# A selective scan's inputs made by transposing scaled copies, and a new order of the work ahead of it

**Trace summary.** One profiled execution on the slowest core, in us unless ns is written; L12 is line 12 of the kernel. 1 busy time (PEld: TensorE's weight loads), 2 busy tenths in 40 slices (PEclk: granted clock), 3 DMA queues, 4 the chain that ended last, 5 costly groups with the idle time before them and its releaser, 6 DMA issues.

```text
span 462.5 us, 10452 instructions
## 1 busy us (share of the span) xinstructions
PE 416.9 (90%) x4240; PEld 288.9 (62%) x4251; DVE 288.6 (62%) x713; ACT 223.7 (48%) x428; POOL 131.4 (28%) x122
## 2 busy tenths in 40 slices
PE   3888998889998999779999999989999899999992
PEld 2445676457765848357788888754666546666662
DVE  5785976656666586766776666663456654444546
ACT  1325564745675267877776666012555542222220
POOL 5829642300133230007667557210000200000001
PEclk9899999999998999979999999998999999999998
DMA  7310000000000000212212210053000000000001
GB/s 182 74 24 1 3 4 2 1 3 3 4 2 0 1 1 1 52 57 69 67 71 68 69 68 35 2 169 104 3 1 4 4 0 1 0 0 2 0 1 45
DMA packets 16883, 13.87 MB, mean 30 GB/s; under 512 B 6548, under 2 KB 14133, under 8 KB 16837
## 3 DMA queue, kind: packets, MB, share of 16 engines
q1 hardware_dynamic: 15538, 12.51, 9.4%
q10 hardware_dynamic: 1299, 0.71, 0.5%
HBM read 12.64 MB, written 0.57 MB: 29 GB/s over the span
## 4 chain that ended last, share of the span: by engine, by line
PE 76%; DVE 12%; ACT 6%; issue 4%; DMA 1%; POOL 1%; ACTq 0%; POOLq 0%; DVEq 0%
PE PS L1780 9%; PE PS L1793 9%; PE PS L1869 6%; PE PS L1873 6%; PE PS L1432 6%; PE PS L1900 6%; PE PS L1378 5%; ACT att L637 3%; PE PS L1411 3%; PE PS L1449 3%; PE PS L1364 3%; PE PS L1496 2%; ACT outT L648 2%; PE PS L1611 2%; DVE XH L905 2%
## 5 line engine op out<-in xcount | busy, mean ns | idle before, releaser
L637 ACT ACTIVATE att<-PS 77x512 f32<-77x512 f32 (+1 forms) x96 | 51.7, 592 | 45.7 <-PE PS L1435 45.7
L942 DVE TENSOR_REDUCE mxp<-PS 128x4 f32<-128x308 f32 (+1 forms) x96 | 48.0, 537 | 33.4 <-PE PS L1411 33.4
L1257 DVE TENSOR_TENSOR_SCAN big<-big,PS 128x768 f32<-128x768 f32 x22 | 38.6, 1754 | 20.7 <-PE PS L1780 20.0
L500 POOL TENSOR_TENSOR rstd<-ve,neg_half 128x1 f32<-128x1 f32 x24 | 13.3, 554 | 120.0 <-DVE ve L1002 120.0
L868 ACT ACTIVATE kM<-PS 128x512 f32<-128x512 f32 x32 | 19.1, 597 | 55.5 <-PE PS L1869 55.5
L1317 DVE TENSOR_TENSOR big<-kM,PS 128x512 f32<-128x512 f32 x32 | 21.9, 688 | 27.3 <-PE PS L1873 26.0
L494 POOL TENSOR_TENSOR rstd<-ve,neg_half 128x4 f32<-128x4 f32 x6 | 6.2, 1032 | 105.2 <-DVE ve L898 105.2
L1793 PE MATMUL PS<-att,ident 128*128 128x512 f32 (+1 forms) x96 | 34.8, 488 | 0.0
L1869 PE MATMUL PS<-xT,V 128*128 128x512 f32 x64 | 33.0, 596 | 1.1 <-DVE xT L1305 0.8
L1873 PE MATMUL PS<-xT,V 128*128 128x512 f32 x64 | 32.7, 592 | 0.0
L1900 PEld LDWEIGHTS PS<-big 128*128 128x128 f32 x256 | 29.7, 192 | 3.3 <-issue 3.3
(11 more groups left out here) (358 smaller groups left out, 893.0 us busy)
## 6 DMA issues: line engine op xcount, KB each, us to landing
kM<-Cdram SPq DMA_DIRECT2D x6, 384.0 KB, 3.5
XH<-Cdram SPq DMA_DIRECT2D x5, 384.0 KB, 3.4
xT<-Cdram SPq DMA_DIRECT2D x5, 384.0 KB, 3.4
V<-in_L_ffn_Wg SPq DMA_DIRECT2D x1, 1024.0 KB, 5.6
V<-in_L_ffn_Wu SPq DMA_DIRECT2D x1, 1024.0 KB, 8.2
out_x<-X SPq DMA_DIRECT2D x2, 256.0 KB, 2.3
ctxN<-in_ctx ACTq DMA_DIRECT2D x1, 308.0 KB
X<-in_x SPq DMA_DIRECT2D x1, 256.0 KB, 3.5
```

The costliest lines, as they stand in the source:

```text
L637: A_(PT[0:nk, i % 2, g], bank4(at.bank("exp", i, g), nk), ACT.Exp, scale=at.scale)\
L942: V_.tensor_reduce(mxp[:, b % 3, g, 0:J], PS[:, at.bank("max", b, g), 0:J * nk].rearrange("p (j k) -> p j k", j=J), axis=AX.X, op=ALU.max) ...
L1257: V_.tensor_tensor_scan(hst[m % NHS], dA[m % NDA], dBu[m % NDB], 0.0, ALU.mult, ALU.add)\
```

**Starting point.**

| what | value |
|---|---|
| median of three runs | 461.68 us |
| profiled execution: its time, its span | 464.32 us, 462.5 us |
| mean granted TensorE clock | 0.977 |
| TensorE busy | 416.9 us (90%) |
| VectorE, ScalarE, GpSimd busy | 288.6, 223.7, 131.4 us |
| router's row turned to columns and read (start of L1169) | 169.81 us |
| both halves of du ready (end of L1242) | 199.27 and 201.14 us |
| first scan, last scan start (L1257) | 207.12 and 291.37 us |
| one scan; one product with C on GpSimd (L593) | 1.75 us; 1.82 us |
| one decay on ScalarE (L816) | 0.93 us |
| one value product group (L1686) | 1.95 us |
| first diagonal product (L1244) | 0.95 us |

**Reference program.**

```python
xn = (x - mu) * rsqrt(var + EPS) * ln_w + ln_b
scores = gelu(xn @ r_w1 + r_b1) @ r_w2 + r_b2      # top 32 of 128 tokens to attention, 96 to the scan
xi, z = split(x_ssm @ in_w)
xc = silu(conv_b + sum(xp[:, j:j + L] * conv_w[:, j] for j in range(4)))
proj = xc @ xproj_w                                # dtp (8), Bm (16), Cm (16)
delta = softplus(dtp @ dt_w + dt_b)
dA = exp(delta[..., None] * A)                     # A = -exp(A_log), 256 channels x 16 states
dBu = (delta * xc)[..., None] * Bm[:, :, None, :]
h_t = dA_t * h_(t-1) + dBu_t                       # for every channel and state
y_t = einsum('bds,bs->bd', h_t, C_t)
y = (y + xc * Dp) * silu(z);  out = y @ out_w
```

**Modification.** ScalarE no longer scales the identity: it makes copies of the transposed du (128 x 256, both halves of the channels) scaled by B of the state, and TensorE transposes a 128 x 128 block of such a copy into PSUM in place of the product with the diagonal. VectorE's diagonal product for state 0 goes away; ScalarE makes its six copies, three of them from PSUM. The copies of z and of the small attention's values move from ScalarE to VectorE. Behind the first addition of softplus TensorE runs 14 products into a bank that is not read before it is written again. Ahead of that the order changes: the second half of the last attention's values is multiplied behind the router's row and copied by ScalarE, a token block moves behind the ranks, the convolution's second half runs one channel half after the other, both projections come ahead of the small attention's scores, and its value products come behind them. Some buffers move.

```diff
--- before.py
+++ after.py
...
-    diagB = [att[:, 1536:1536 + W768].rearrange("p (k t) -> p k t", k=NK), qTflat[:, 0:W768].rearrange("p (k t) -> p k t", k=NK)]
+    scaled = [[att[:, 1536 + 256 * k:1536 + 256 * (k + 1)] for k in range(NK)],
+              [qTflat[:, 256 * k:256 * (k + 1)] for k in range(4)] + [att[:, 3072 + 256 * k:3072 + 256 * (k + 1)] for k in range(2)]]
     hst = [big[:, (6 + i) * W768:(7 + i) * W768] for i in range(2)] + [untransposed[:, W768:2 * W768]]
-    hC = [att[:, 768:1536], att[:, 2304:3072], att[:, 3072:3840], spare(ctxN)]
+    hC = [att[:, 768:1536], R[:, 0:6, :].rearrange("p b d -> p (b d)"), Pa[:].rearrange("p n k -> p (n k)")[:, 0:W768], spare(ctxN)]
     NDA, NDB, NHS, NHC = len(dA), len(dBu), len(hst), len(hC)
...
         for c in range(2):
             copy_out(f"srow.{c}", half(Srow, c), bank4, bias=rb2[:])
-        for b in range(4):
+        token_in(0)
+        copy_out("v5.1", V5[:, HB:B, :, 0:HD], lambda i: bank4(i, NC).rearrange("p b (h d) -> p b h d", h=H), ACT.Copy)
+        for b in range(1, 4):
             token_in(b)
         table(ACT.Silu)
...
-        first_tap(0)
-        first_tap(1)
+        def conv_silu(c, h):
+            act.wait_ge(event("conv"), 2 * (DC - 1) * c + ((DC - 1) * (h + 1) if c else NH * (DC - 2) + h + 1))
+            A_(xc[:, h, c * W384:(c + 1) * W384], acc[:, h, c, :], ACT.Silu).then_inc(event("xc_ready"), 1)
+
+        for n in range(3):
+            first_tap(n)
         act.wait_ge(event("chosen_ready"), 1)
         A_(chosenT[:].rearrange("p b k -> p (b k)"), PS[:, 0, 0:B * KSEL], ACT.Identity, scale=lnwb4[:, 0:1], bias=lnwb4[:, 1:2])\
             .then_inc(event("chosen_copied"), 1)
-        first_tap(2)
+        conv_silu(0, 0)
         first_tap(3)
-
-        def conv_silu(c):
-            for h in range(NH):
-                act.wait_ge(event("conv"), c * NH * (DC - 1) + NH * (DC - 2) + h + 1)
-                A_(xc[:, h, c * W384:(c + 1) * W384], acc[:, h, c, :], ACT.Silu).then_inc(event("xc_ready"), 1)
-
+        conv_silu(0, 1)
         act.wait_ge(event("chosen_ready"), 2)
         A_(qTa, PS[:, 1, 0:B * KSEL].rearrange("p (b k) -> p b k", b=B), ACT.Identity, bias=bqk4[:, 0:1])\
             .then_inc(event("chosen_copied"), 1)
-        conv_silu(0)
         act.wait_ge(event("small"), 3)
-        for j in range(J):
-            ins = A_(kMa[:, j, :, :], PS[:, 1, B * KSEL:2 * B * KSEL].rearrange("p (b k) -> p b k", b=B), ACT.Identity,
-                     scale=headmask[:, j:j + 1], bias=mb4[:, j:j + 1])
-        ins.then_inc(event("chosen_copied"), 1)
-        conv_silu(1)
+
+        def small_keys(j):
+            return A_(kMa[:, j, :, :], PS[:, 1, B * KSEL:2 * B * KSEL].rearrange("p (b k) -> p b k", b=B), ACT.Identity,
+                      scale=headmask[:, j:j + 1], bias=mb4[:, j:j + 1])
+
+        small_keys(0)
+        small_keys(1)
+        conv_silu(1, 0)
+        small_keys(2)
+        conv_silu(1, 1)
+        small_keys(3).then_inc(event("chosen_copied"), 1)
         table(ACT.Exp)
...
             w = slice(c * W384, (c + 1) * W384)
-            act.wait_ge(event("proj_ready"), 3 * c + 3)
+            act.wait_ge(event("proj_ready"), 2 * c + 4)
             sized = act_step.then(A_(sp_exp[:, :, w], PS[:, 4 + 2 * c:6 + 2 * c, 0:W384], ACT.Abs))
...
-        def values_copy(n):
-            act.wait_ge(event("chosen_ready"), 3)
-            A_(half(vaM, n), bank4(2 + n), ACT.Copy).then_inc(event("chosen_copied"), 1)
-
-        values_copy(0)
         table(ACT.Exp)
-
-        def z_copy(n):
-            h, c = n % NH, n // NH
-            act.wait_ge(event("z_ready"), n + 1)
-            A_(zs[:, h, c * W384:(c + 1) * W384], PS[:, 3, 0:W384], ACT.Copy).then_inc(event("z_copied"), 1)
...
         def scale(s):
-            if s == 1:
-                act.wait_ge(event("BT_copied"), 1)
             if s >= 2:
                 act.wait_ge(event("dBu_ready"), NH * (s - 1))
             for k in range(NK):
-                ins = A_(diagB[s % 2][:, k, :], ident[:], ACT.Identity, scale=BT[:, k, s:s + 1])
+                ins = A_(scaled[s % 2][k], duT[:, k, :], ACT.Identity, scale=BT[:, k, s:s + 1])
             ins.then_inc(event("scaled"), 1)
 
         act.wait_ge(event("duT_ready"), 1)
         A_(duT[:, 0:NK // 2, :], PSflat[:, 4 * 512:4 * 512 + W768].rearrange("p (k d) -> p k d", k=NK // 2), ACT.Identity)\
             .then_inc(event("duT0_copied"), 1)
+        act.wait_ge(event("duT0_copied"), 1)
+        act.wait_ge(event("BT_copied"), 1)
+        for k in range(NK):
+            if k == NK // 2:
+                act.wait_ge(event("duT_ready"), 2)
+            ins = A_(scaled[0][k], duT[:, k, :] if k < NK // 2 else PSflat[:, 6 * 512 + 256 * (k - NK // 2):6 * 512 + 256 * (k - NK // 2) + 256],
+                     ACT.Identity, scale=BT[:, k, 0:1])
+        ins.then_inc(event("scaled"), 1)
         decay(0)
         decay(1)
+        act.wait_ge(event("duT1_copied"), 1)
...
                 scale(s + 2)
             if NH * s + 4 < NH * DS:
                 decay(NH * s + 4)
-            if s == 0:
-                values_copy(1)
-            if 8 <= s < 12:
-                z_copy(s - 8)
         act.wait_ge(event("z_copied"), 2 * NH)
         A_(zs[:], zs[:], ACT.Silu).then_inc(event("z_gate"), 1)
         for c in range(2):
             act.wait_ge(event("turned"), c + 4)
-            A_(half(PermT, c), bank4(3 + 4 * c), ACT.Copy).then_inc(event("z_copied"), 1)
+            A_(half(PermT, c), bank4(3 + 3 * c), ACT.Copy).then_inc(event("chosen_copied"), 1)
...
+                [(j, h) for h in range(NH) for j in range(DC - 2, -1, -1)]
+            for j, h in taps:
+                if j == DC - 2:
+                    dve.wait_ge(event("tap"), NH * c + h + 1)
...
-            dve.wait_ge(event("proj_ready"), 3 * c + 1)
+            dve.wait_ge(event("proj_ready"), c + 1)
...
         projections(0)
+        projections(1)
         dve.wait_ge(event("sa_ready"), 2)
         Sa = PS[:, 0:2, :].rearrange("p a (n k) -> p a n k", k=KSEL)
         step(V_.tensor_reduce(mxa[:].rearrange("p (a n) -> p a n", a=2), Sa, axis=AX.X, op=ALU.max))
         V_.tensor_tensor(Pa[:].rearrange("p (a n) k -> p a n k", a=2), Sa,
                          mxa[:].rearrange("p (a n o) -> p a n o", a=2, o=1).to_broadcast([128, 2, H, KSEL]), ALU.subtract)\
             .then_inc(event("small_attention"), 1)
-        projections(1)
...
-        dve.wait_ge(event("BT_copied"), 1)
-        V_.tensor_tensor(diagB[0], ident[:].rearrange("p (o t) -> p o t", o=1).to_broadcast([128, NK, 128]),
-                         BT[:, :, 0:1].to_broadcast([128, NK, 128]), ALU.mult).then_inc(event("first_inputs"), 1)
-        for i in range(NDA):
-            if i == NDA - 1:
-                dve.wait_ge(event("duT_ready"), 2)
+        dve.wait_ge(event("chosen_ready"), 3)
+
+        def first_zero(i):
 
             V_.memset(dA[i].rearrange("p (b t) -> p b t", b=B)[:, :, 0:1], 0.0)
+
+        first_zero(0)
+        first_zero(1)
+        for n in range(2):
+            V_.tensor_copy(half(vaM, n), bank4(2 + n)).then_inc(event("small_attention"), 1)
+        dve.wait_ge(event("duT_ready"), 2)
+        first_zero(2)
 
         def scan(m):
             dve.wait_ge(event("dBu_ready"), m + 1)
             dve.wait_ge(event("dA_ready"), m + 1)
             if m >= NHS:
                 dve.wait_ge(event("hC_ready"), m - NHS + 1)
+            if m == 0:
+                dve.wait_ge(event("small_attention"), 3)
             V_.tensor_tensor_scan(hst[m % NHS], dA[m % NDA], dBu[m % NDB], 0.0, ALU.mult, ALU.add)\
                 .then_inc(event("h_ready"), 1)
 
+        dve.wait_ge(event("scaled"), 1)
         V_.tensor_copy(duT[:, NK // 2:NK, :], PSflat[:, 6 * 512:6 * 512 + W768].rearrange("p (k d) -> p k d", k=NK // 2))\
-            .then_inc(event("first_inputs"), 1)
+            .then_inc(event("duT1_copied"), 1)
...
                 step(V_.tensor_tensor(rsa[:], outs, rsa[:], ALU.mult))
+            if 18 <= n < 26 and n % 2 == 0:
+                m = (n - 18) // 2
+                h, c = m % NH, m // NH
+                dve.wait_ge(event("z_ready"), m + 1)
+                V_.tensor_copy(zs[:, h, c * W384:(c + 1) * W384], PS[:, 3, 0:W384]).then_inc(event("z_copied"), 1)
...
             product(aring, f"router.{c}", rw1[:], half(xT, c), rows=D // 2)
-        values(1)
 
         def token_in(b):
...
         ins.then_inc(dring.full, 1)
-        for b in range(1, 5):
+        values(1)
+        for b in range(1, 4):
             token_in(b)
         i = fill(dring, "rank")
         for b in range(B):
...
         pe.wait_ge(event("unsel"), 1)
         M_(PS[:, i, 0:B], after[:], unsel[:], start=True, stop=True).then_inc(dring.full, 1)
-        for b in range(5, B):
+        for b in range(4, B):
             token_in(b)
 
         dring.drain(pe)
 
-        def inner_inputs(c):
+        def inner_inputs(c, h):
             pe.wait_ge(event("perm"), c + 1)
```

(82 more changed lines are left out.)

**Predicted.** The prediction took ScalarE to bound the scan loop at 2.12 us a scan, just above TensorE's 2.0. From 461.7 us it took 18 (loop), 2.5 (du to first scan) and 2.5 (order): about 439 us, range 434 to 447.

**Outcome.** Faster: a run takes 4.0% less time than it did.

The changed kernel took 443.3 us (median of four, 442.61 to 444.12) against 461.06 us before (median of four): the ratio is 0.9603, with a 95% interval of 0.9549 to 0.9656. The prediction said 439, with 434 to 447 as its range. The profiled execution took 442.61 us, with a span of 440.8 us.

The account below looks back on a forecast made before the run.

Parts of the forecast that it names:

- The loop's sum: Scan loop, first to last scan: 31 steps at 2.12 to 2.15 us take about 66.5 us, 18 less than 84.25.
- The bound named for the loop: Scan loop: ScalarE becomes the bound at 2.12 us a scan, just above TensorE's 2.0 us.
- ScalarE's work: Scan loop: six copies at 2.4 us each group plus two decays of 0.93 us, 4.25 us for two scans.
- From du to the first scan: Ahead of the loop: higher clock from unread products and a shorter chain, about 2.5 us less.
- The new order ahead of du: Ahead of du: projections before the small attention bring softplus forward; with the router's row, 2.5 us less.
- The tail: Part behind the last scan: claimed to stay as it was, no gain or loss.
- The sum: Whole kernel: 461.7 - 18 - 2.5 - 2.5 = about 439 us.
- The way to slower: Scan loop: TensorE, waiting for ScalarE, falls to half clock, 4 us a scan, about 495 us; chance of slower 0.02.

Follow-up runs that it names:

- second trace of the kernel before: The kernel before the change, run again unchanged for another trace: 460.3 us, with a span of 458.5 us.

**Why the prediction was right in the sum, and where its steps missed.**

**The cause.** The change made the kernel about 18 us faster (461.06 to 443.3 us) because the inputs of each scan cost TensorE half the time, in a loop that TensorE bounds. With the diagonal products alone put back, and everything else of the change kept, the kernel took 459.62 us and the loop from first to last scan 84.25 us; with the transposes it takes 67.32 us, and it took 84.25 us before. All other parts together were worth 1.55 us (461.17 to 459.62; ratio 0.9966, interval 0.9942 to 0.999).

**The loop's sum was right within a microsecond, in part by luck.** The prediction took 0.70 us for six transposes from four that had taken 0.63 us, and 1.3 us for the sums into y: 2.0 us of TensorE a scan. Measured were 0.65 and 1.30, and 1.95 us for a plain step. That part was right. It then took a slower pace, 2.12 to 2.15 us of ScalarE, for all 31 steps, and got 66.5 us; 67.3 were measured. No stretch of the loop ran at that pace. Plain steps alone would make 31 x 1.95 = 60.5 us; the start of the loop (11.27 us for five steps) adds 1.5, and the eight steps with products of z add 5.5. The pace was 6 us too slow over the loop, and 7 us of longer steps were left out. The two errors nearly cancelled.

The Trainium skill, "TensorE: Matmul & The Clock Gate", section "Terms", has the transpose mode four times faster for FP32. The measurement decides, and against the product of the same six blocks the factor here is two: 1.33 us to 0.65 us.

**The bound named for the loop was wrong.** The prediction made ScalarE the bound, at 2.12 us a scan. ScalarE's copies of 256 columns take 2.50 us for six, as the changed kernel's trace shows, and with two decays 4.03 us for a pair of scans, 2.02 a scan; a plain step of the loop takes 1.95 us, which is TensorE's 0.65 + 1.30. With half of the copies left out the loop shortened by 1.2 us only (66.12), all of it in the first five steps; with half of the transposes left out it shortened by 3.9 us (63.4), and then ScalarE had no idle time from 204 to 255 us. TensorE bounds most of the loop, ScalarE its start, and the two lie within 4% of each other.

How TensorE can set the pace when ScalarE needs a little more for a pair (4.03 against 3.90 us) is seen in the changed kernel's trace. The first line is busy time in a stretch in which both were full; the others are the copies of states 4 and 8 and the transposes that read them:

```profile
221.00:238.00 17.00, 17.00 (x87) 11.83 (x86) 16.74 (x14) 17.00 (x35) 15.27 (x10) 1.00 0.32 102
```
```profile
216.86 2.50 ACT L821 ACTIVATE att<-big,BT 128x256 f32<-128x256 f32 x6
...
220.51 0.82 PE L1793 MATMUL PS<-ident,att 128*128 128x128 f32 x6
...
233.00 2.49 ACT L821 ACTIVATE att<-big,BT 128x256 f32<-128x256 f32 x6
...
236.09 0.82 PE L1793 MATMUL PS<-ident,att 128*128 128x128 f32 x6
```

The copies were done 1.15 us ahead of their use for state 4 and 0.60 us ahead for state 8: ScalarE lost some of its lead with every pair, and the longer steps with z came before it was used up. A longer row of plain steps would end up at ScalarE's 2.02 us, as an estimate from these numbers; no run here shows it.

ScalarE's work was put 0.1 us a scan too high because the decays were taken one at a time at 0.93 us each: two in a row take 1.74, and a group overlaps the next by about 0.1 (2.50 + 1.74 is 4.24, the groups come 4.03 apart). For the copies the prediction has 0.38 us from one to the next and 2.4 us for six, which don't fit together; they come 0.40 us apart.

The Trainium skill, "ScalarE: Activation LUTs", section "What ACT_TABLE_LOAD costs", gives 186 ns + 0.833 ns a column, 93 ns more for a pointer operand and an overlap of 93 ns: by that, as an estimate, a copy of 256 columns with its scale by pointer takes 492 ns and six of them 2.49 us. The trace agrees, with 498 ns and 2.50 us.

**The steps with z were left out of the prediction.** It spread the loop evenly over 31 steps. The eight steps with the four products of z took 21.1 us instead of 8 x 1.95 = 15.6. Each such product lengthens a pair of scans by 0.9 us, before (6.15 against 5.26 us) as after. The rest is new: VectorE now copies z between two scans, and TensorE stands idle for 0.35 us until that copy is there, with the next sums and inputs behind it in its queue. Three pairs of scans last 5.40 us so, 1.5 more than a plain pair. The next lines, of the changed kernel's timeline, show the copy, the wait and the scan behind it:

```profile
248.80 0.53 DVE L1279 COPY V<-PS 128x384 f32<-128x384 f32 x1
...
249.39 1.13 PE L1766 MATMUL PS<-X,big 128*128 128x96 f32 x8 [0.35 <-DVE V L1279]
...
252.53 1.75 DVE L1259 TENSOR_TENSOR_SCAN big<-big,PS 128x768 f32<-128x768 f32 x1 [1.54 <-PE PS L1793]
```

With these copies on ScalarE the later pairs took 4.79 us, but the first took 6.23, since TensorE waited 1.18 us for ScalarE's copy there, and the loop gained 0.4 us. So moving the copy mostly moved the wait. The kernel took 440.41 us so (439.12 to 443.95, four runs), 2.9 less than with the whole change by the medians; the loop explains 0.4 of it, and the move of z's copies to VectorE did not show itself as a gain.

**From du to the first scan the prediction held.** It expected 2.5 us less, from a higher clock and a shorter chain. The trace shows 5.2 us after, against 7.8 and 6.8 in two traces of the kernel before, whose granted clock was 0.61 and 0.75 there. Without the 14 unread products the granted clock in this stretch was 0.73 instead of 1.00, and it lasted 6.4 us: the products are worth 1.2 us. Against the execution of the kernel before at nearly the same clock (6.8 us at 0.75) that leaves 0.4 us for the shorter chain; no run undoes that part by itself.

**The new order ahead of du gave almost nothing, and this step failed.** The prediction took 2.5 us from the router's row and from softplus. Measured from the start of the normed tokens' write (159.92 us after, 159.78 before), the last operation of du's first half starts 0.4 us earlier (38.15 us after that start instead of 38.53). Four lines of the changed kernel and then four of the kernel before show where it went: the products with in_w, the inner inputs, and the start of softplus for its two halves.

```profile
173.37 3.68 PE L1386 MATMUL PS<-inw,xT 128*128 128x512 f32 x8
...
176.89 2.81 PE L1674 MATMUL PS<-X,big 128*128 128x96 f32 x24
...
190.20 0.81 ACT L785 ACTIVATE big<-PS 128x768 f32<-128x768 f32 x1 [1.84 <-PE PS L1710]
...
192.74 0.80 ACT L785 ACTIVATE big<-PS 128x768 f32<-128x768 f32 x1
```
```profile
174.28 2.82 PE L1378 MATMUL PS<-inw,xT 128*128 128x512 f32 x6
...
176.94 1.92 PE L1667 MATMUL PS<-X,big 128*128 128x96 f32 x16
...
189.53 0.81 ACT L778 ACTIVATE big<-PS 128x768 f32<-128x768 f32 x1 [0.72 <-PE PS L1700]
...
193.15 0.81 ACT L778 ACTIVATE big<-PS 128x768 f32<-128x768 f32 x1 [0.97 <-PE PS L1700]
```

The router's row was ready 0.9 us earlier (168.93 against 169.81). But TensorE was busy for 13.65 of the 14 us from 163 to 177 both before and after: the work taken from ahead of the row was done behind it, and the inner inputs started at the same time (176.94 and 176.89). Behind that stood twelve taps of the convolution on VectorE, nearly back to back from 178.7 to 185.8 us in both kernels, which the prediction had not put into its chain. And of the projections' move little arrived: the second one was copied 3.6 us earlier (187.32 against 190.95), but the products that softplus reads still stood behind the small attention's scores, which ran from 187.22 us. Softplus' first half began 0.7 us later (190.20) and its second 0.4 earlier (192.74): the chain ends with the second. These are readings of two traces; no run put the old order back by itself.

**The tail stayed**, as predicted: 169.2 us after the last scan, and 169.4 in the second trace of the kernel before. The first trace had 171.1, in a stretch where the clock was 0.81 from 308 to 317 us, which the second did not show.

**The sum.** The loop gave 17 us, du to first scan 1.6 to 2.6, the order 0.4: 19 to 20 us by the traces, 17.8 by the medians. What is between is of the size by which executions of one kernel differ: the two traces of the kernel before reach the stage at 158.5 and 159.8 us. The forecast of 22.7 us less was 4.9 us too high against the medians. Of this 2.1 us are the order, 1 us the loop, and up to 0.9 the way from du to the first scan; for the last 1 to 2 us no run here gives a cause.

**The way to slower did not happen.** The prediction named half clock in the loop as the way to a slower kernel. The granted clock there was 1.00 throughout. The Trainium skill, "TensorE: Matmul & The Clock Gate", section "Part 4: PE-mode transpose", says that the full clock doesn't engage for transposes. Here they are about a third of TensorE's time (0.65 of 1.95 us a step), products are the rest, and the clock held; a loop of transposes alone was not run.

**What to carry to other kernels.**

A product with a diagonal matrix of FP32 can be had as a transpose of a scaled copy, here at half of TensorE's time. It moves work to the engine that makes the copies (six took 2.50 us instead of 1.86), so the two engines' times for a step have to be added up from back-to-back groups, not from single instructions: here they came within 4% of each other. Taking work from ahead of a result gained almost nothing here, as the engine that does it was full all the way to the next stage; look first at its busy time in the whole stretch and at the engine that paces the stage behind it. An engine that copies a result between two links of a chain can make the producer wait for the chain, as with z here. And a forecast that comes out right is worth taking apart by stretches: here a pace that was too slow hid the steps that had been left out.

**What the runs showed of the hardware.**

- A transposed 128 x 128 FP32 block costs TensorE 0.11 us in a stream, a product of the same block 0.22 us, in two instructions; one transpose lasts 0.27 us from its start to its end.
- In the changed kernel without its unread products, after 3.74 us of idle time the granted clock was 0.73 on the mean of the next 6.4 us, between the two levels of 1.2 and 2.4 GHz; after the unread products it was 1.00, and six transposes took 0.87 us instead of 1.16 and 1.41.
- The same stretch of the same kernel (du to the first scan, behind 4.50 us of idle time) had a granted clock of 0.61 in one execution and 0.75 in another, and lasted 7.8 and 6.8 us.
- Two ScalarE operations of 760 columns in a row take 1.74 us, one alone 0.93, and the next group begins before they end: a sum of single ones came out 0.1 us a scan too high for a full engine.
